# Decoder layer on eight cores: score matmuls over 126 and 128 rows, identity matmuls in held banks, steps laid out anew

**Trace summary.** One profiled execution on the slowest core, in us unless ns is written; L12 is line 12 of the kernel. 1 busy time (PEld: TensorE's weight loads), 2 busy tenths in 40 slices (PEclk: granted clock), 3 DMA queues, 4 the chain that ended last, 5 costly groups with the idle time before them and its releaser, 6 DMA issues.

```text
span 476.2 us, 8364 instructions; the slowest of 8 cores (471.3 to 476.2 us)
## 1 busy us (share of the span) xinstructions
PE 397.5 (83%) x3226; PEld 213.1 (45%) x3226; DVE 308.1 (65%) x570; ACT 250.1 (53%) x437; POOL 214.3 (45%) x131
## 2 busy tenths in 40 slices
PE   0965399788978669697699889988999989989995
PEld 0731157444454332242235333333566665548852
DVE  1539657478477979776776766577568854365642
ACT  3424059567373572283367688874686465314410
POOL 7000335754562664247246666872645558500000
PEclk9995579789579675555967855557699999999999
DMA  8786346745724250631113462371100000000001
GB/s 214 209 201 140 89 178 179 204 169 79 257 77 149 38 119 22 95 90 46 39 46 90 57 189 90 77 167 46 45 2 2 2 2 1 2 22 24 1 1 44
DMA packets 18567, 41.74 MB, mean 88 GB/s; under 512 B 3424, under 2 KB 9696, under 8 KB 18144
## 3 DMA queue, kind: packets, MB, share of 16 engines
q1 hardware_dynamic: 18528, 41.20, 33.4%
HBM read 33.72 MB, written 1.05 MB: 73 GB/s over the span
## 4 chain that ended last, share of the span: by engine, by line
PE 54%; DVE 20%; issue 8%; DMA 7%; ACT 5%; POOL 3%; SPq 3%; POOLq 0%; DVEq 0%; ACTq 0%
PE ps_f L619 10%; PE ps_f L792 7%; PE ps_a L697 7%; PE ps_v L750 6%; PE ps_s L719 6%; DVE mcol L1156 3%; PE ps_a L808 3%; PE ps_s L792 3%; PE ps_a L792 3%; DVE mcol L1159 3%; DMA area_ops<-qk_h 2%; PE ps_s L619 2%; SPq L587 2%; PE ps_a L692 2%; DMA area_ops<-mrow 2%
## 5 line engine op out<-in xcount | busy, mean ns | idle before, releaser
L981 POOL TENSOR_TENSOR area_prob<-area_prob 128x1024 f16<-128x1024 f32 x96 | 184.8, 1935 | 107.8 <-ACT area_prob L917 106.6
L917 ACT ACTIVATE area_prob<-ps_s 128x512 f32<-128x512 f32 x192 | 108.1, 601 | 34.6 <-PE ps_s L719 18.8
L1159 DVE TENSOR_REDUCE mcol<-ps_a 128x1 f32<-128x512 f32 x128 | 84.5, 685 | 25.1 <-PE ps_a L697 24.3
L697 PE MATMUL ps_a<-area_ops 48*128 48x512 f16 x128 | 65.8, 535 | 8.8 <-DVE mcol L1159 5.9
L750 PEld LDWEIGHTS ps_v<-values,area_prob 128*128 128x128 bf16 (+1 forms) x1536 | 54.5, 104 | 41.4 <-issue 22.6
L750 PE MATMUL ps_v<-values,area_prob 128*128 128x33 f16 (+1 forms) x1536 | 63.5, 193 | 6.1 <-ACT sums L926 5.9
L719 PE MATMUL ps_s<-area_ops 50*128 50x512 f16 x128 | 59.3, 492 | 4.6 <-ACT area_prob L917 2.6
L1156 DVE TENSOR_REDUCE mcol<-ps_a 128x2 f32<-128x512 f32 x64 | 42.6, 686 | 20.6 <-PE ps_a L692 20.2
L692 PE MATMUL ps_a<-area_ops 48*128 48x256 f16 x128 | 29.9, 334 | 15.5 <-DVE mcol L1156 8.9
L990 POOL TENSOR_TENSOR rrms<-msq,small 128x8 f32<-128x8 f32 x8 | 13.5, 1692 | 50.3 <-DVE msq L1199 46.2
L792 PE MATMUL ps_f<-fx_l,w 128*128 128x256 f16 x144 | 33.9, 281 | 0.0
(11 more groups left out here) (197 smaller groups left out, 694.4 us busy)
## 6 DMA issues: line engine op xcount, KB each, us to landing
area_act<-in_w_ffn SPq DMA_DIRECT2D x48, 512.0 KB, 4.6
area_ops<-qk_h SPq DMA_DIRECT2D x32, 128.0 KB, 4.6
area_prob<-in_wa SPq DMA_DIRECT2D x4, 512.0 KB, 9.5
area_ops<-qk_l SPq DMA_DIRECT2D x16, 128.0 KB, 5.0
hid<-in_xT SPq DMA_DIRECT2D x2, 512.0 KB, 5.4
area_prob<-in_wa SPq DMA_DIRECT2D x1, 1024.0 KB, 13.4
area_act<-in_wx SPq DMA_DIRECT2D x1, 1024.0 KB, 14.4
hid<-in_ctx_in SPq DMA_DIRECT2D x2, 512.0 KB, 5.2
```

What stands on the lines that cost most here:

```text
L697: last = pe.matmul(bank_a(s), q_op[0:ROWS_A, i * P:(i + 1) * P], k_op[0:ROWS_A, h * D:(h + 1) * D], start=True, stop=True)
L917: act.activation(prob32[t % N32][:, half * BANK:(half + 1) * BANK], bank(s), ACT.Exp, scale=SCALE)\
L981: pool.tensor_tensor(prob_lo[t % NPL], prob32[t % N32], prob_hi[t % N32], ALU.subtract)\
L1159: dve.tensor_reduce(mcol[:, g % NG, n:n + 1], bank_a(s), AX.X, ALU.max).then_inc(a_free.sem, 1)
```

**Timings so far.**

- time, median of 3 runs: 485.15 us (476.58 to 499.32)
- the profiled execution's own time: 478.24 us
- its span on the slowest core (others 471.3 to 474.1): 476.2 us
- mean granted TensorE clock, all cores: 0.782 to 0.787 (core 1: 0.784)
- busy share: TensorE, weight load, VectorE, ScalarE, GpSimd: 83%, 45%, 65%, 53%, 45%
- instructions of TensorE: 3226 matmuls
- share of the chain that ended last: TensorE 54%, VectorE 20%, issue 8%, DMA 7%, ScalarE 5%

**Computes.**

```python
# setup: x and ctx are (16, 256, 512) float32; D = 512, 16 heads, FFN width 2048
def attn(x):          # differential attention, 2 x 16 score matrices of 16 channels
    q1, q2, k1, k2, v = split(x @ Wq.T), split(x @ Wk.T), x @ Wv.T
    p1 = softmax(einsum('bthd,bshd->bhts', q1, k1) * hd ** -0.5)
    p2 = softmax(einsum('bthd,bshd->bhts', q2, k2) * hd ** -0.5)
    a = p1 @ v - lambda_full * (p2 @ v)
    a = a * rsqrt(mean(a * a, -1) + 1e-5) * subln_weight * (1 - LAMBDA_INIT)
    return a @ Wo.T
def xattn(x, c):      # attention over the 512 columns, 256 channels, 16 heads of 16
    q, k, v = Wq @ x + bq, Wk @ c + bk, Wv @ c + bv
    p = softmax(einsum('bhkt,bhks->bhts', q, k) * 0.25)
    return Wo @ einsum('bhts,bhks->bhkt', p, v) + bo
def ffn(x):           # weights rounded to -1, 0, 1 times mean(|W|)
    return (silu(x @ wu.T) * (x @ wg.T)) @ wd.T
x = layernorm(x + attn(x)); x = layernorm(x + xattn(x, ctx)); x = layernorm(x + ffn(x))
```

**Change tried.** The query operand is filled with 0 and the key operand with -1 over all 128 rows at the start. A then reads rows 0 to 125 and S rows 0 to 127, and the two rows of the maximum lie at 126 and 127. Before some steps, a new function keep_busy issues matmuls of the identity tile, 240 columns each, into a bank that TensorE holds and that the step then writes or, for AV, into columns of the bank that AV doesn't use; WARM gives their number for each step (87 in all). A number as key is a turn, other keys are a kind of step and the batch. The 48-row and 50-row forms are gone. Nearly every entry of TIMES and LAG keeps its kind and some have a new value; LAG no longer names the steps that an engine doesn't have.

```diff
-ROWS_A = 48
-ROWS_B = 50
+ROWS_A = 126
+ROWS_B = 128
...
+WARM_COLS = 240
...
 TIMES = {
-    "DN 1 0 step": 3.23, "DN 1 1 step": 1.05, "W X": -0.34, ...
+    "DN 1 0 step": 3.03, "DN 1 1 step": 1.05, "W X": -0.24, ...
...
+WARM = {
+    "4": 6, "11": 4, "12": 4, "17": 4, "19": 1, "21": 1, "30": 2, "37": 4, "49": 2, "57": 4, "63": 5, "73": 3,
+    "77": 2, "80": 2, "91": 1, "92": 4, "94": 2, "QKP 0": 24, "OP2P 1": 2, "DN 1": 4, "A 0 1": 2, "A 1 2": 4,
 }
...
                     if which and at == 0 and i == 0:
-                        sp.wait_ge(s_rows, 1)
+                        sp.wait_ge(s_rows, 2)
...
-                        sp.dma_start(q_op[48 + half:49 + half, g * GCOLS:(g + 1) * GCOLS], mrow[32 * half:32 * half + 8, g % NG, :])\
+                        sp.dma_start(q_op[ROWS_A + half:ROWS_A + half + 1, g * GCOLS:(g + 1) * GCOLS], mrow[32 * half:32 * half + 8, g % NG, :])\
                             .then_inc(max_in[g % NG].sem, 16)
...
+            square = ident[:, :].bitcast(f16)
+
+            def keep_busy(dst, n, start=True):
+
+                for _ in range(n):
+                    pe.matmul(dst, square[:, 0:P], square[:, 0:WARM_COLS], start=start, stop=True, skip_group_check=True)
+
             def step(s):
                 kind = s[0]
                 if HAD_BANK.get(s):
                     reader, last = release(HAD_BANK[s])
                     pe.wait_ge(reader.sem, reader.at(last))
+                if kind in BANK_KINDS and s[2:] in ((0,), (0, 0)):
+                    keep_busy(bank(s)[:, 0:WARM_COLS], WARM.get(f"{kind} {s[1]}", 0))
...
                 elif kind == "A":
                     b, st, i = s[1:]
                     a_slot(s)
                     half = A_ITEMS[st] * GROUPS // 2
+                    if i == 0:
+                        keep_busy(bank_a(s)[:, 0:WARM_COLS], WARM.get(f"A {b} {st}", 0))
                     if b == 0 and st == 1 and i == 0:
-                        pe.wait_ge(s_rows, 1 + NB)
+                        pe.wait_ge(s_rows, 2 + NB)
...
                 elif kind == "AV":
...
                         if n >= 1:
                             pe.wait_ge(av_free.sem, av_free.at(AV_RING[n - 1]))
+                    keep_busy(ps_v[:, BANK - WARM_COLS:], WARM.get(str(turn(s)), 0), start=first)
...
-            for n, (rows, value) in enumerate([(k_op[32:50, :], -1.0)]
+            for n, (rows, value) in enumerate([(q_op, 0.0), (k_op, -1.0)]
                                               + [(v[:, :, 64:65], 1.0) for v in v1]
                                               + [(neg_half, -0.5), (round_col[:, :], -ROUND)]):
                 pool.wait_ge(*((s_rows, n) if n else (s_pool, 2)))
                 pool.memset(rows, value).then_inc(s_rows, 1)
-            pool.wait_ge(s_rows, 3 + NB)
+            pool.wait_ge(s_rows, 4 + NB)
```

More of the change, by code:

```diff
@@ L67 @@
 TIMES = {
[16 rows of a table removed]
-    "FTP step": 1.56,
[16 rows of a table added]
+    "LN2S": 1.55, "LN2N": 1.64, "FTP": 1.68, "FTP step": 1.63,
+}
+WARM = {
+    "4": 6, "11": 4, "12": 4, "17": 4, "19": 1, "21": 1, "30": 2, "37": 4, "49": 2, "57": 4, "63": 5, "73": 3,
+    "77": 2, "80": 2, "91": 1, "92": 4, "94": 2, "QKP 0": 24, "OP2P 1": 2, "DN 1": 4, "A 0 1": 2, "A 1 2": 4,
 }
@@ L88 @@
         "DN": -0.6, "FTP": 0.42, "S": -0.22, "V2P": -0.06, "WSP": 0.01, "OPP": 0.07, "UGP": -0.11, "A": 0.03,
[8 rows of a table removed]
+        "ATP": 0.01, "AV": 0.06, "K2P": -0.05, "OP2P": -0.04, "OTP": -0.26, "Q2P": -0.02, "QKP": -0.4, "T": 0.03,
+        "VVP": 0.02,
     },
     "act": {
[L99 to L103, removed]
[4 rows of a table removed]
+        "S": 0.26, "AVE": 0.19, "QK": -0.14, "VV": -0.28, "V2": 0.26, "K2": 0.45, "Q2": 0.5, "AT": 0.05, "OT": 0.23,
+        "FT": 0.58, "X1": -0.15, "UG": 0.16, "UL": 0.47, "CS": -0.02, "WA": 0.07, "XS": -0.55, "WQ": -0.32,
+        "WR": -0.41,
     },
     "dve": {
[1 row of a table removed]
[1 row of a table added]
         "FTL": 0.39, "LN1": 0.17, "LN2": 0.09, "UG": 0.01, "UL": 1.74, "FV": 0.01, "XSL": 0.11, "CSL": 0.01,
[7 rows of a table removed]
[2 rows of a table added]
     },
     "pool": {
[3 rows of a table removed]
-        "LN2N": 2.35, "LOADX": 0.25, "LWO": -0.02, "OP2P": 0.7, "OPP": 4.59, "OPS": -1.95, "OT": -0.92, "OTL": 1.06,
[5 rows of a table removed]
+        "SUB": 0.17, "R1B": -0.03, "FV": 1.46, "LN1S": 0.3, "LN2S": -0.07, "VONES": 0.09,
     },
     "sp": {
[9 rows of a table removed]
+        "T": 1.2, "WD": 0.75, "OPS": -1.0, "XC": 0.05, "FN": 0.39, "LOADX": -0.05, "LWO": 0.62, "XT": -0.57,
     },
```

**Effect.** The edit saved 5.6% of the run time.

The kernel after takes 450.53 us (median of 4 runs, 449.69 to 457.76), against 481.27 us for the kernel before, which now has 4 runs. The ratio is 0.944 with a 95% interval of 0.9396 to 0.9483. It leaves out disturbed runs, which the two medians hold (457.76 us after; 485.15 and 499.32 us before). The profiled execution took 449.93 us, and the span of its slowest core, core 7, is 448.0 us against 476.2.

The account below looks back on a forecast made before the run. The prediction took TensorE to carry the chain through the attention turns, held at the low clock by few rows. Its sum was 478.2 - 15 (products) - 14 (turns) + 2 (identity matmuls), about 451 us, range 430 to 474.

Parts of the forecast that it names:

- The clock is held down by few rows of the score matmuls, not by idle time: Attention turns, 280 to 320 us: clock 0.50 with TensorE always busy; score matmuls use only 48 or 50 of 128 rows.
- The clock rises in most of the 206 us at the low level: Whole kernel: mean clock 0.784 means some 206 us at the low level; expected high in most of them.
- Products 15 us: Twelve-matmul products in the chain: each falls from 2.67 to 1.42 us, a dozen at the low level, 15 us saved.
- turns 14 us: Attention turns: 8% of the remaining 170 us or so goes, 14 us saved.
- a dozen pieces of the chain: Product pieces of the chain at the low level, each expected to fall from 2.67 to 1.42 us.
- a gain of 8%: Attention turns: the part taken of the remaining 170 us or so, 14 us.
- the 19% that ScalarE would allow: Attention turns: ScalarE is busy 16.18 us of 20, so at most 19% of the remaining time can go.
- the next engine: Attention turns: ScalarE comes next after TensorE, 16.18 us busy of 20; from 180 to 200 us VectorE is fuller, 17.97 us.
- The identity matmuls cost 2 us: After the start: 63 identity matmuls take 7 us at the high level, of which 2 us lie on the path.
- the 7 us that they take: After the start: 63 identity matmuls of about 0.11 us each at the high level.
- The prediction's rival: Clock does not follow the rows: 63 identity matmuls cost 13 us, kernel about 491 us; slower by over 2% given 0.07.
- The second memset fits in GpSimd's wait: GpSimd: the second memset, 6.92 us like the first, fits in its 10.60 us of waiting.

**Why the prediction was right in its sum, and where its terms missed.**

The main cause: filling the rows of the score matmuls lifts TensorE's clock, and nothing else in the change helps. With the rows filled alone the kernel took 449.8 us, 0.9394 of the kernel before; with order and identity matmuls but the old rows (48 and 50 in place of 126 and 128) it took 483.9 us, 1.0121.

**The clock is held down by few rows of the score matmuls, not by idle time: right for the dense turns.** It was read from the kernel before: from 280 to 300 us TensorE was busy for all of 20.00 us at a granted clock of 0.50 (1.2 GHz), and from 360 to 380 us, no busier, at 1.00 (2.4 GHz) with products over 128 rows. With the rows filled and the old order of steps, the clock from 280 to 300 us is 0.83. With 48 rows again in the score matmuls for the maxima (step A) and 128 kept in the others (step S), it is 0.50 there, and the kernel takes 469.4 us. What the added rows hold plays no part that shows: with zeros in both operands in 62 of them it takes 447.1 us. That the rows count is shown by these runs; why they do stays open. The Trainium skill, "TensorE: Matmul & The Clock Gate", Part 1, says that the gate follows how busy the engine has been, with 1.2 GHz for idle and 2.4 GHz for busy. The trace agrees for waits, as below, but the 20 us at 0.50 with an engine that was busy all the time show that matmuls over few rows can leave the clock down as well, and there the measurement decides.

**The clock rises in most of the 206 us at the low level: only just.** The mean of the slowest core is now 0.896, which leaves 2 x (1 - 0.896) x 448 = 93 us at the low level, so 113 of 206 us are gone. What is left lies about waits, self-attention's above all (0.83 from 41 to 190 us). One such place, timeline of TensorE in the kernel after:

```profile
226.60 0.58 PE L591 MATMUL ps_f<-act_h,wx_h 128*128 128x512 f16 x1 [4.66 <-DVE act_l L1079]
226.98 0.63 PE L591 MATMUL ps_f<-act_l,wx_h 128*128 128x512 f16 x1
...
231.28 0.66 PE L734 MATMUL ps_v<-values,area_prob 128*128 128x33 f16 x16
231.77 0.42 PE L591 MATMUL ps_f<-act_h,wx_h 128*128 128x512 f16 x1
232.03 0.38 PE L591 MATMUL ps_f<-act_l,wx_h 128*128 128x512 f16 x1
```

TensorE waited 4.66 us for act_l; then matmuls of 512 columns came 0.43 us apart (the low level) until about 231.7 us, and 0.22 us apart (the high level) after that.

**Products 15 us, turns 14 us: the split missed, the sum held.** The prediction took all of a dozen pieces of the chain, each six or twelve matmuls of a product, to go from 2.67 to 1.42 us, and the attention turns to give 14 us. In the chain after, five such pieces are still slow. A fast one and a slow one, start and duration in us:

```profile
68.30 1.31 PE ps_f L591 x12
...
137.14 2.65 PE ps_f L591 x12
```

Seven pieces that save 1.25 to 1.36 us each are about 9 us, an estimate (2.67 us less 1.42 or 1.31 us). The two spans differ by 28.2 us; with 9 us for the products and 4 us lost to the identity matmuls, some 23 us are left for the turns, an estimate too, where the prediction had 14. The prediction had taken a gain of 8% there, of the 19% that ScalarE would allow; the phases show that cross-attention gave 21 us (211 to 190) and self-attention 6, products and turns together. ScalarE did become the next engine, as forecast: its share of the chain went from 5% to 10%. That the sum came out within 1 us is luck in part: 6 us too much for the products, 9 us too little for the turns and 2 us too little for the identity matmuls nearly cancel.

**The identity matmuls cost 2 us: it is 4.** The prediction put 2 us of the 7 us that they take on the path. Without them the kernel took 446.4 us (ratio 0.9352 against 0.944), and the clock did not fall: it was 0.897 to 0.912 over the cores, and with them 0.888 to 0.909 on the six cores that nothing else held down. They stand ahead of a step's last waits, in TensorE's own order, so when the work behind them is ready they delay it. The 24 that stand at the start end 4.5 to 5.9 us before the first product, which then starts at the low level as without them.

**The new order: not priced.** The prediction's sum has no term for it. Alone it made the kernel 0.6% slower (480.6 us), and with the rows filled it made no difference that the runs can show (446.4 us with the new order, 449.8 with the old, and the intervals overlap). The prediction's rival was that the clock would not follow the rows; 13 us of identity matmuls at the low level would then bring the kernel to about 491 us. The change with the old rows shows that price: 483.9 us, against 480.6 with the identity matmuls left out as well, so about 3 us and not 13.

**The second memset fits in GpSimd's wait: right.** The two memsets of the operands took 13.91 us together in the kernel after, and GpSimd still waited 3.56 us behind them.

**What to carry to other kernels.**

Read the granted clock beside TensorE's busy share. Where a low clock follows a wait, as after the 4.66 us above, look at the wait. Where it stands under a full engine with matmuls over few rows, try more rows: here zeros served in 62 of the added ones, they cost no matmul time and one more memset ahead of the first use, and brought 6%. Fill all kinds of matmul that share the stretch, for with one of two kinds filled the gain was 1.8%. Before adding matmuls that compute nothing, try the kernel without them, for in this one they cost about 1% and the mean clock was no higher with them. And take of a faster TensorE only what the next engine leaves: here some two thirds of what left it in the chain came back on the other engines and in transfers.

**What the runs showed of the hardware that was not expected.**

In the kernel with the rows filled alone, two cores of one die ran part of cross-attention, with FFN matmuls between the turns, at a granted clock that is neither level. Cores 5 and 7 of that run, both from 340 to 360 us:

```profile
340.00:360.00 20.00, 17.20 (x211) 12.57 (x208) 14.38 (x29) 11.01 (x23) 10.51 (x7) 1.00 0.01 2
...
340.00:360.00 20.00, 19.23 (x194) 13.32 (x195) 14.92 (x29) 10.04 (x20) 10.54 (x6) 0.81 0.01 1
```

Cores 6 and 7 were at 0.81 for those 20 us and cores 4 and 5 at 1.00. A 256-column matmul of the FFN took 306 ns on core 7 against 272 ns in the kernel after, and the two cores took 448.0 and 449.6 us where the other six took 438.7 to 444.7. So this slowdown sets the time of that execution, and the gain of the rows alone may be a little larger than its ratio says. The Trainium skill, "TensorE: Matmul & The Clock Gate", Part 1, tells of a peak-current limit of 13/16 (0.81) that takes a whole die once three of its cores run dense matmuls. The value agrees; the extent does not, for two cores of the die kept 1.00.

It is not peculiar to that kernel. In the profile of the kernel after, cores 2 and 3 were held in the same way in self-attention, with means of 0.864 and 0.854, while cores 0 and 1 of their die had 0.893 and 0.904. Core 3:

```profile
80.00:100.00 20.00, 17.33 (x187) 12.25 (x185) 16.00 (x32) 13.91 (x29) 14.47 (x8) 0.81 0.75 197
```

So a mean clock below the others' on a pair of cores says nothing about the change under test. Why these pairs, and whether the -1 in the added rows has a part in it, stays open: the profile with zeros there had no core below 0.888, but another execution of that kernel had four cores at 0.777 to 0.790.
